# Two blocks joined, gathers first at the start of the experts, and the second batch's steps moved by one gate product

### What does this kernel compute?

```python
x = x + cross_attention(layernorm(x), ctx)        # 16 heads; the text part of the context and its image part (257 rows)
h = layernorm(x)                                  # the experts: 64, each token takes 8
w, idx = top_k(softmax(h @ gate.T), 8); w = w / sum(w)
g, u = h @ w_gate[e], h @ w_up[e]                 # (512 -> 192), for the rows of expert e
x = x + sum_k w[k] * ((silu(g) * u) @ w_down[e_k])
h = layernorm(x)                                  # the last stage, per batch of 256 tokens
s = h @ mem.T / sqrt(512); s = where(mask, s, -1e30)
x = x + softmax(s) @ mem                          # mem: the same context, 256 rows per batch
h = layernorm(x)
g, u = (h @ G.T) * gs, (h @ U.T) * us             # ternary weights, 512 -> 1408
x = x + ((silu(g) * u) @ D.T) * ds
```

### What does the change do?

It does the following:

- Experts and last stage become one block. Where the barrier was, each engine waits for the semaphore `s_over`, which the DMA queue's engine raises once the last `y` is stored. `Wdn` and `hT` now lie where the raw weights were.
- All eight results of batch 0 are added in the experts' part (`early` is `range(K)`); the sixteenth gather takes the first of the fifteen buffers again. The loads of mask, memory and scales follow directly behind the last store; `Wdn` is loaded once the last addition is done.
- At the start of the experts GpSimd issues two gathers before it copies the second list of indices. VectorE's low parts of the first weights wait for that copy, and the load of the fourth expert's weights waits for all four gathers.
- While batch 0's gate products run, the steps of batch 1 stand one gate product later (`late`), on all engines. For that, batch 0 is peeled off the loop. `norm_3(1)` on ScalarE comes behind the first Silu.
- Of batch 1's 16 additions, five come ahead of batch 0's maxima (two before), seven ahead of its read (seven before), two ahead of `low(0)` (two before) and two behind it (five before).

```diff
@@ -1155,13 +1152,12 @@
         poolI = Steps(nc, ctx, "m_poolI", ["idx"])
-        firsts, early = range(TPB), range(K - 1)
+        firsts, early = range(TPB), range(K)
...
@@ -1199,6 +1195,9 @@
             for u in range(2):
                 eng.sem_inc(s_y[u], 16)
+
+            for u in range(GB):
+                eng.wait_ge(s_g[u], 16)
...
@@ -1216,9 +1215,10 @@
                         stores(i)
                 else:
                     each_group(eng, begin, groups, stores)
+
             for u in range(2):
                 eng.wait_ge(s_y[u], groups * 32 + 16)
-            apart(eng, s_apart)
+            eng.sem_inc(s_over, 1)
...
@@ -1234,9 +1234,12 @@
                 apart(eng, s_apart)
...
             name(0, 0)
+            for u in range(2):
+                gather(0, u, 0)
             name(1, 1)
-            for u in range(GB):
+            for u in range(2, GB):
                 gather(0, u, 0)
             groups = used_groups(eng, endb)
...
@@ -1269,11 +1272,13 @@
                     n = k * TPB + i
                     if n >= AHEAD:
                         eng.wait_ge(s_early[n % AHEAD], n // AHEAD * 16)
-                        apart(eng, s_apart)
-                    eng.indirect_dma_start(raw_rows[n], None, y_dram, bass.IndirectOffsetOnAxis(ap=slot8[:, i, k:k + 1], axis=0)).then_inc(s_early[n % AHEAD], 16)
+                    if n >= len(raw_rows):
+                        m = n - len(raw_rows)
+                        dveE.wait(eng, 0, f"k{m // TPB}_{m % TPB}")
+                    apart(eng, s_apart)
+                    eng.indirect_dma_start(raw_rows[n % len(raw_rows)], None, y_dram, bass.IndirectOffsetOnAxis(ap=slot8[:, i, k:k + 1], axis=0)).then_inc(s_early[n % AHEAD], 16)
             for u in range(GB):
                 eng.wait_ge(s_g[u], (groups + 1) * 16)
-            apart(eng, s_apart)
...
@@ -1391,6 +1396,7 @@
                 last = eng.memset(ph[i][IB:P, P:2 * P], 0.0)
             last.then_inc(s_clear, 1)
             eng.tensor_copy(identr[:, :], ident[:, :]).then_inc(s_identr, 1)
+            poolI.wait(eng, 1, "idx")
             W.low_gu(eng, 0, 0)
...
@@ -1570,20 +1573,18 @@
         dveY = Steps(nc, ctx, "f_dveY", [n for i in TI for n in (f"s{i}", f"o{i}")])
...
         actC = Steps(nc, ctx, "f_actC", each("n", "x3T", "e", "pT") + each("n4_", "x4Th"))
         actG, actH = Steps(nc, ctx, "f_actG", [f"g{f}" for f in fs]), Steps(nc, ctx, "f_actH", [f"h{f}" for f in fs])
-        block = ctx.enter_context(nc.Block())
         def by_batch(eng, one):
-            with eng.Fori(0, B - 2) as b:
+
+            one(0, True, True, 1)
+            with eng.Fori(1, B - 2) as b:
                 one(b, True, True)
             one(B - 2, True, False)
             one(B - 1, False, False)
         @block.sync
         def _(eng):
-
-            for i in TI:
-                eng.wait_ge(s_g[i][K - 1], 16)
             for s in s_o:
...
             eng.dma_start(ds_[:, :], a["down_s"].unsqueeze(0).to_broadcast([P, D])).then_inc(s_s, 16)
-            dveA.wait(eng, 0, f"k{K - 1}_{TPB - 1}")
+            added.wait(eng, 0, f"k{K - 1}_{TPB - 1}")
+            apart(eng, s_apart)
             eng.dma_start(Wdn[:, :, :].rearrange("p f d -> p (f d)").bitcast(F32), ffn_d).then_inc(s_ffn, 16)
             peC.wait(eng, 0, f"r{TPB - 1}")
...
@@ -1648,7 +1650,7 @@
...
-            gather(0, places[-TPB:])
+            eng.wait_ge(s_over, 1)
             Chain(nc, ctx, "f_poolc", eng)(eng.memset(minus_half[:, :], -0.5))
...
@@ -1661,7 +1663,7 @@
                 n = 0
                 for f in fs:
                     low(b, f)
-                    if b < B - 1 and f == 7:
+                    if b < B - 1 and f == 7 + (b == 0):
...
             all_exact = eng.value_load(exact[0:1, 0:1], min_val=0, max_val=1)
             turn(0, "x4T", "n4_")
-            def gate_up(b, more, way):
+            def gate_up(b, more, way, late):
                 beside = {1: lambda: turn(b + 1, "x3T", "n"), 2: lambda: scores(b + 1), 4: lambda: turn_probs(b + 1), 6: lambda: read(b + 1)}
                 for f in fs:
-                    if more and f in beside:
-                        beside[f]()
+                    if more and f - late in beside:
+                        beside[f - late]()
...
@@ -1781,18 +1785,20 @@
...
             def add_expert(b, i, k):
                 t = b * TPB + i
...
@@ -1885,30 +1891,31 @@
                     add_expert(b, i, k)
-            eng.sem_inc(dveA.sem, TPB * (K - 1))
-            dveA.at = TPB * (K - 1)
-            add(0, adds[-TPB:])
+            for i in TI:
+                added.wait(eng, 0, f"k{K - 1}_{i}")
+            eng.sem_inc(dveA.sem, TPB * K)
+            dveA.at = TPB * K
             moments_a(0)
             scales_a(0)
             eng.wait_ge(s_m, 16)
             link(eng.tensor_reduce(valid[:, :], open8[:, :, :], axis=AX.X, op=ALU.max))
             negatives(0)
             find_odd()
-            add(1, adds[:2])
+            add(1, adds[:5])
             maxima(0)
             find_exact()
-            add(1, adds[2:9])
+            add(1, adds[5:12])
             read_in(0)
             moments_4(0)
             scales_4(0)
-            add(1, adds[9:11])
+            add(1, adds[12:14])
             low(0)
...
@@ -1919,8 +1926,8 @@
...
-                    if more and f in beside:
-                        beside[f](b + 1)
+                    if more and f - late in beside:
+                        beside[f - late](b + 1)
                     if more2:
                         add(b + 2, adds[n:n + ADDS.get(f, 0)])
                         n += ADDS.get(f, 0)
...
@@ -2002,8 +2009,10 @@
...
-                    if more and f in beside:
-                        beside[f](b + 1)
+                    if late and f == 0:
+                        norm_3(1)
+                    if more and f - late in beside:
+                        beside[f - late](b + 1)
                 high(b, FC - 1)
                 if more:
                     norm_4(b + 1)
...
```

More of the change, by code:

```diff
@@ L1043, with __init__ @@
 class ExpertWeights:
-    def __init__(self, nc, ctx, a):
+    def __init__(self, nc, ctx, both, a):
         sb = lambda name, shape, dt=F32: ctx.enter_context(nc.sbuf_tensor(name, shape, dt))
-        sem = lambda name: ctx.enter_context(nc.semaphore(name))
+        sem = lambda name: both.enter_context(nc.semaphore(name))
         self.a = a
@@ L1125, in norm_scales, with experts @@
     link(eng.scalar_tensor_tensor(lnp[:, :, 1], mv[:, :, 0], -1.0, lnp[:, :, 0], ALU.mult, ALU.mult))
[L1128 to L1135, removed]
+def experts(nc, block, ctx, h_dram, y_dram, W, Wgu, ffn_d, X, slot8, w8, spares, low_bits, s_ffn, s_over, blk_tok, endb, blk_tab, ident):
+    with ExitStack() as held_here:
+        sb = lambda name, shape, dt=F32: held_here.enter_context(nc.sbuf_tensor(name, shape, dt))
+        ps = lambda name, shape, dt=F32: held_here.enter_context(nc.psum_tensor(name, shape, dt))
         sem = lambda name: ctx.enter_context(nc.semaphore(name))
@@ L1450, in _ @@
             dveD.wait(eng, FC - 1, "words")
-            eng.tensor_tensor(low_bits[:, :], low_bits[:, :], held[:, WORDS, :].bitcast(I32), ALU.bitwise_or)
+            dveB.done(eng.tensor_tensor(low_bits[:, :], low_bits[:, :], held[:, WORDS, :].bitcast(I32), ALU.bitwise_or), "bits")
             dveE.start(eng)
@@ L1458, in _ @@
                         dveE.wait(eng, 0, f"k{k - 1}_{i}")
-                    dveE.done(eng.scalar_tensor_tensor(X[:, i, :], raw_rows[n], w8[:, i, k:k + 1], X[:, i, :], ALU.mult, ALU.add), f"k{k}_{i}")
+                    dveE.done(eng.scalar_tensor_tensor(X[:, i, :], raw_rows[n % len(raw_rows)], w8[:, i, k:k + 1], X[:, i, :], ALU.mult, ALU.add), f"k{k}_{i}")
         @block.scalar
@@ L1520, in _, with finish @@
             out(last, GB - 1, eng.snap(used * 32, min_val=T * K // P * 8, max_val=NBLK * 8))
-def finish(nc, a, out, y_dram, X, spares, spare, slot8, w8, Wgu, Wdn, ffn_d, low_bits, s_ffn, ident):
+        return dveE
+def finish(nc, block, ctx, a, out, y_dram, X, spares, spare, slot8, w8, Wgu, ffn_d, low_bits, s_ffn, s_over, added, ident):
     TI, fs, GUB = range(TPB), range(FC), 3
@@ L1535, in finish @@
     GATHERS = {1: 1, 2: 2, 3: 1, 4: 1, 5: 1, 6: 1, 7: 1}
-    with ExitStack() as ctx:
-        sb = lambda name, shape, dt=F32: ctx.enter_context(nc.sbuf_tensor(name, shape, dt))
-        ps = lambda name, shape, dt=F32: ctx.enter_context(nc.psum_tensor(name, shape, dt))
+    with ExitStack() as held_here:
+        sb = lambda name, shape, dt=F32: held_here.enter_context(nc.sbuf_tensor(name, shape, dt))
+        ps = lambda name, shape, dt=F32: held_here.enter_context(nc.psum_tensor(name, shape, dt))
         sem = lambda name: ctx.enter_context(nc.semaphore(name))
+        Wdn = sb("ffn_d", [P, FC, D], F32R)
+        hT = [sb(f"hT_{h}", [P, FC, S], F32R) for h in ("high", "low")]
         G = sb("G", [P, TPB, K, D])
@@ L1551, in finish @@
```

(32 more changed lines are left out.)

### Where does the old version spend its time?

One profiled execution on the slowest core, in us unless ns is written; L12 is line 12 of the kernel. 1 busy time (PEld: TensorE's weight loads), 2 busy tenths in 40 slices (PEclk: granted clock), 3 DMA queues, 4 the chain that ended last, 5 costly groups with the idle time before them and its releaser, 6 DMA issues. The chain is left out here.

```text
span 1559.7 us, 37577 instructions
## 1 busy us (share of the span) xinstructions
PE 1415.3 (91%) x8673; PEld 1194.8 (77%) x8674; DVE 1025.2 (66%) x2093; ACT 897.2 (58%) x2027; POOL 607.4 (39%) x698
## 2 busy tenths in 40 slices
PE   7999899999844999999999999999981689999998
PEld 5887666667723888888888989888871578888888
DVE  5555588876687686767677676666644566776742
ACT  4554598873365676666676666766641334444442
POOL 1223387861112322323332233323235476666422
PEclk9999799999955999999999999999995799999999
DMA  6221692001162688878877877777656554444200
GB/s 222 82 82 57 243 362 83 2 5 48 61 250 72 212 286 272 279 267 279 271 259 267 284 255 252 261 239 260 234 155 217 179 180 137 133 138 134 76 14 29
DMA packets 93285, 278.20 MB, mean 178 GB/s; under 512 B 12757, under 2 KB 12886, under 8 KB 92502
## 3 DMA queue, kind: packets, MB, share of 16 engines
q1 hardware_dynamic: 69526, 199.67, 36.8%
q0 software_dynamic: 23680, 77.61, 16.2%
HBM read 209.07 MB, written 76.81 MB: 183 GB/s over the span
## 5 line engine op out<-in xcount | busy, mean ns | idle before, releaser
L1235 POOL DMA_INDIRECT xg<-h_rows,idx x168 | 192.3, 1145 | 459.3 <-PE m_x L1287 451.4
L1302 PE MATMUL m_g<-wgu_high,bxTh 128*128 x660 | 235.6, 357 | 1.6 <-DVE bxTl L1373 1.4
L1302 PE MATMUL m_g<-wgu_low,bxTh 128*128 x660 | 223.4, 338 | 0.0
L1302 PE MATMUL m_g<-wgu_high,bxTl 128*128 x660 | 223.3, 338 | 0.0
L1739 PE MATMUL f_g<-x4T_high,ffn_gu 128*128 128x256 f32 x704 | 175.9, 292 | 9.8 <-DVE f_hid L1920 5.9
L1739 PE MATMUL f_g<-x4T_low,ffn_gu 128*128 128x256 f32 x704 | 168.9, 282 | 0.0
L1081 DVE TENSOR_TENSOR wgu_low<-raw_gu,wgu_high (+1 forms) x64 | 112.5, 1757 | 83.6 <-ACT wgu_high L1071 81.3
L1373 DVE TENSOR_TENSOR bxTl<-m_x,bxTh 128x512 fp32r<-128x512 f32 x166 | 114.6, 691 | 79.8 <-ACT bxTh L1469 66.1
L1487 ACT ACTIVATE y<-m_y 128x512 f32<-128x512 f32 x164 | 98.2, 599 | 104.9 <-PE m_y L1322 79.0
L1322 PE MATMUL m_y<-wd_high,hidTm 128*128 x328 | 143.9, 439 | 5.5 <-DVE hidTm L1387 3.6
L1739 PEld LDWEIGHTS f_g<-x4T_high,ffn_gu 128*128 128x128 f32 x704 | 134.7, 191 | 15.2 <-DVE f_hid L1920 7.6
(11 more groups left out here) (266 smaller groups left out, 3295.4 us busy)
## 6 DMA issues: line engine op xcount, KB each, us to landing
raw_gu<-in_exp_gu SPq DMA_DIRECT2D x64, 768.0 KB, 6.6
y_rows<-y SPq DMA_DIRECT2D x164, 256.0 KB
raw_d<-in_exp_d SPq DMA_DIRECT2D x64, 512.0 KB, 7.6
y_rows<-zero SPq DMA_DIRECT2D x64, 256.0 KB, 3.4
ffn_gu<-ffn_gu_words SPq DMA_DIRECT2D x1, 5632.0 KB, 22.6
raw_c<-in_ctxT SPq DMA_DIRECT2D x16, 256.0 KB, 2.6
X<-in_x SPq DMA_DIRECT2D x4, 1024.0 KB, 5.6
h_rows<-h SPq DMA_DIRECT2D x16, 256.0 KB, 2.0
```

Source lines behind the costliest of these rows:

```text
L1235: eng.indirect_dma_start(xg[:, u, :].bitcast(F32), None, h_dram, bass.IndirectOffsetOnAxis(ap=idx[half][:, u:u + 1], axis=0)).then_inc(s_g ...
L1302: m = eng.matmul(pg[u % 2][:, 0:2 * I], xT[l][:, u % 2, c, :], W.gu[r][:, buf * DC + c, :], start=c == 0 and n == 0, stop=c == DC - 1 and ...
```

### How fast was the old version?

| what | value |
|---|---|
| median of 3 runs | 1559.76 us (1558.67 to 1567.97) |
| the profiled execution: time, span | 1561.42 us, 1559.7 us |
| TensorE busy, VectorE, ScalarE, GpSimd | 91%, 66%, 58%, 39% |
| TensorE, 491 to 500 us and 500 to 520 us (start of the experts) | 0.00 and 16.63 us busy |
| TensorE, 1160 to 1187 us, granted clock | 4.95 us busy, 0.63 |
| TensorE, 1187 to 1225 us, granted clock | 15.08 us busy, 0.68 |
| TensorE, 1225 to 1270 us, granted clock | 35.01 us busy, 0.85 |
| TensorE, 1286 to 1328 us, granted clock | 41.40 us busy, 1.00 |
| first gate product of the experts (L1302) | 504.07 us |
| load of the fourth expert's weights issued (L1061) | 494.77 us |
| scores of batch 0 on TensorE (L1699) | 1199.18 us, 4.66 us long |
| maxima of batch 0 begin (L1823) | 1207.82 us |
| additions right ahead of batch 1's moments (L1791) | 5 from 1225.06 us, 3.39 us together |
| batch 1's norm turned on TensorE (L1690) | 1232.48 us, after 3.56 us of waiting for ScalarE |
| last of 16 gathers of batch 2 in a row (L1629) | 1250.31 us, 0.95 us long |

### What was predicted before the run?

The prediction took chains of waits around TensorE, not its work, to set the times at the change. It summed 4.8 + 12.4 - 2 = about 15 us sooner, so 1545 us, range 1539 to 1552.

### What happened to the run time?

About level: a run takes 0.25% less time than it did.

The changed kernel takes 1556.19 us in the median (1552.29 to 1561.68, 20 runs), the kernel before 1559.37 us (1553.54 to 1567.97, 20 runs). The ratio is 0.9975, 95% interval 0.9965 to 0.9985: 3.9 us faster (0.0025 x 1559), where 15 were forecast. The profiled execution took 1556.91 us, with a span of 1555.2 us.

A forecast was written before the change was run, and what follows sets the result against it.

The forecast's parts named there:

- 4.8 us from the start of the experts: Start of the experts: first gather's rows near 495.5, first gate product near 499.3 instead of 504.07, about 4.8 us, kept by the experts.
- 10.4 us from the joined block and its order of additions: Between experts and TensorE's resuming in batch 0's gate products: 6.4 + 4 + 2 us sooner, less perhaps 2 for the loads.
- 2 us for the loads: End of the experts: earlier loads share the DMA engines with the last gathers, costing perhaps 2 us.
- the move was put at next to nothing: Batch 0's gate products: the gate product put into TensorE's 3.56 us wait is worth little by itself.
- Moments 6.4 us sooner: Between the stages: two additions replacing the post-barrier ones start at 1183.9 and 1185.4; moments start near 1186.1 instead of 1192.49.
- Another 4 us, for the wait for the mask: Batch 0's maxima: without VectorE's 6.14 us mask wait, another 4 us, if five of batch 1's additions fit beside the scores.
- Two additions ahead of batch 1's moments, not five: 2 us: Ahead of batch 1's moments on VectorE: two additions stand right ahead instead of five, 2 us sooner.
- The products resume when GpSimd does; the filled wait becomes a longer one there: Batch 0's gate products on TensorE: resume with GpSimd, 12.4 us sooner; the filled 3.56 us wait lengthens the wait on GpSimd's gathers.

### Why the forecast of 15 us missed, and where 3.9 us came from

**The main cause.** The forecast was 4.8 us from the start of the experts and 10.4 us from the joined block and its order of additions, after 2 us for the loads; the move was put at next to nothing. Measured, the start gives about 5 us and the joined block about 4, and moving batch 1's steps by one gate product takes some 5 us back. With the start alone in the kernel before, the ratio is 0.9968 (5.0 us); with everything but the move it is 0.9943 (8.9 us); with the move it is 0.9975 (3.9 us). The price of the move is clear of the intervals (0.9927 to 0.996 without it, 0.9965 to 0.9985 with it). The 4 us are the difference of the first two ratios, whose intervals overlap a little (0.9953 to 0.9983 for the start alone). The joined block was not run by itself. In the traces it shows as 108.4 us from the experts' end to batch 1's first gate product with the move undone, after 113.5 in the kernel before and 110.9 with the start alone, so 2.5 to 5.1 us.

In the traces of the kernel before and the changed one, all that was forecast behind the experts, 10.4 us, came to 0.4 (113.5 to 113.1 us from the experts' end to batch 1's first gate product). Missing are 1.0 us at the moments, 3.0 at the maxima, 1.3 in GpSimd's 16 gathers, 2.0 until TensorE resumes and 2.8 from there on, each told below. (The experts' end is VectorE's `low_bits` step. Moments are mean and variance for the norm of a batch, on VectorE; the deviations are GpSimd's step of the same norm; maxima are those of the softmax, on VectorE; the first low part is GpSimd's first `hT_low`.)

**The start of the experts: right.** 4.8 us were forecast from two gathers going first, ahead of the weight load and of VectorE's low parts. The first gather took 1.23 us instead of 3.59, and the first gate product came 4.4 us sooner after the routing's end (9.63 us instead of 14.00). Put alone into the kernel before, it gave 5.0 us. The trace shows gathers lengthened beside VectorE's low parts, which are subtractions of two tiles: 3.59 us before, and in the changed kernel 2.48 us for the third one, which now meets them, against 0.95 for the second and the fourth. The Trainium skill, "SBUF — State Buffer", in its box on the "DVE blocks DMA" trap under "SBUF: two separate sides", says that while VectorE runs an operation in a 2-port mode, GpSimd is kept from the port pair that they share and can't write the descriptors of a DMA that it issues. The lengthening is of that kind; that it comes from the port, no run here shows.

**"Moments 6.4 us sooner", less 2 us for the loads: the loads were mis-sized.** From the experts' end to the last of 14 additions it takes 16.1 us in the kernel before (13.7 and 14.4 in two other kernels with the old joint); to the last of 16, 21.7 us in the changed one. With the loads held back until these additions were done it took 17.6. So the loads cost 4.1 us (2.9 to 4.3 against all kernels with early loads) and not 2, and two additional rows at the forecast 1.5 us each are in line with the rest. Moments came 22.8 us after the experts' end instead of 26.2: 3.4 us sooner, and only 1.1 and 1.7 us sooner than in those two kernels.

**"Another 4 us, for the wait for the mask": not there.** VectorE's wait of 6.14 us for the mask is gone, yet from moments to maxima it takes 14.30 us after 15.33 before, and 14.4 and 14.5 in the two other kernels with the old joint. The maxima do begin right behind the scores, as the forecast wanted (0.11 us), but the scores end 14.2 us after the moments and not 11.4 us as before. A step was overlooked: four gathers of batch 1 stand ahead of batch 0's deviations on GpSimd, and in the joined block they wait for batch 0's last addition (first one at 1185.28, 4.28 us idle). The deviations follow moments by 5.4 us instead of 2.3, at 1190.05, and norm and scores with them. Besides, the five additions fill VectorE until 1198.89, just when the scores end (1198.85). With these gathers freed from that wait the deviations ran 5.3 us sooner and maxima only 1.9, as the additions then wait for their rows. So two limits stood behind the mask.

**"Two additions ahead of batch 1's moments, not five: 2 us": right.** From batch 0's maxima to GpSimd's deviations of batch 1 it takes 20.26 us instead of 22.35. The 16 gathers behind them then took 21.2 us instead of 19.9, so that 0.8 us of it was left at the first low part (42.67 us after the maxima instead of 43.46). In all five kernels with the move or most of it the gathers took 20.8 to 21.2 us, in the three without it 19.9 to 20.4; the cause was not examined.

**"The products resume when GpSimd does; the filled wait becomes a longer one there": the step that failed.** It took the moved steps as harmless. On VectorE batch 1's maxima, and on ScalarE its exponentials, used to run at the second gate product, while GpSimd issued its 16 gathers; moved to the third, they stand behind the `f_hid` that waits for those gathers' end. TensorE therefore resumed 3.39 us after GpSimd's first low part (1241.63 to 1245.02) instead of 1.38 us, had the probabilities still to turn, and waited 11.92 us instead of 5.92. With the move undone it resumed 1.37 us after it, and batch 1's first gate product came 72.27 us after batch 0's maxima instead of 76.01. With only maxima and exponentials put back it resumed 1.37 us after it as well, and that gate product came 70.85 us after the maxima. By the trace these two are most of what the move costs; by the times that is not settled, as that last kernel gained 1.9 us over the changed one and stays 3.1 us behind the one with the move undone, both within the intervals.

**After the long wait the clock is low for longer.** TensorE resumes at a granted clock of 0.50, the 1.2 GHz level. In the kernel before, after a wait of 5.92 us, it was at that level for the first 3 us and at 1.00 half a microsecond later; in the changed kernel, after 11.92 us, for the first 5.5 us:

```profile
1256.16:1257.66 1.50, 1.50 (x5) 0.62 (x4) 0.32 (x1) 0.78 (x2) 1.17 (x3) 1.00 0.33 76
```

```profile
1248.52:1250.02 1.50, 1.50 (x9) 1.50 (x8) 1.45 (x3) 0.62 (x2) 1.24 (x1) 0.50 0.00 0
```

(busy time by stretch, 3.5 to 5.0 us after TensorE resumed, in the kernel before and the changed one; the third number from the end is the granted clock.) The two kernels with waits of 5.9 us had some 3 us at the lower level, the six with waits of 8.0 to 12.9 us had 4 to 6 us; among these six it did not grow with the wait (5.3 us after 7.99, 4.2 after 9.26, 4.6 after 12.92). From resume to batch 1's first gate product it takes 27.12 us before, 29.04 with the move undone and 29.95 in the changed kernel, where 0.8 us of turned probabilities are in it too. Half of the longer time at the lower level is about 1.1 us of the 1.9 with the move undone (an estimate: (5.3 - 3.1) / 2, as a product takes 0.21 us from start to start there and 0.12 at the upper one); the rest was not traced. With the move undone GpSimd's first low part came 1.6 us sooner after batch 0's maxima than before (41.86 us against 43.46), and the 1.9 us behind it took that back.

**What stays open.** The move alone, put into the kernel before, lengthens the same stretch by 5.7 us in its trace (71.96 to 77.65), but the times show 1.0006 (0.9991 to 1.002), and its profiled execution was 5.3 us slower than its median. So it is not shown that the move costs 5 us in the kernel before too. In the changed kernel trace and times agree on the size of its cost: 4.8 us from the experts' end to batch 1's first gate product in the traces (113.13 against 108.38), and 5.0 us in the times. Open is also how much of the joined block's 4 us lies where it was sought: ahead of the experts, where nothing was changed, its five kernels reached the routing's last step at 487.9 to 488.8 us, the three with the old joint at 490.1 to 492.5.

### What carries over to other kernels?

Before moving a step later to fill a wait, look at what the in-order engines that feed it do next: a step that ran during another engine's long job may land behind the end of that job. When a wait is taken away (the mask here), list all that ends within a microsecond or two of it, as the next limit is often close. Loads moved up to where an engine idles are not free if the data on the critical path come through the same DMA engines. When a change has several parts, run each part away from it: here one part took back as much as another gave, and the total alone showed neither.

### What was not expected of the hardware?

Six loads of together about 1.5 MB, issued behind each other within 3.1 us, held back indirect gathers of 256 KB so that GpSimd waited up to 3.28 us for a single landing; with the loads held back, it issued the same gathers 1.2 to 1.7 us apart. The Trainium skill, "DMA: Bandwidth & Descriptors", says in the paragraph on arbitration under "Queues, rings and completion order" that each DMA engine takes turns between the queue rows that have work, a packet at a time. The trace agrees in that neither went first: a gather issued at 1167.62 landed after 7.3 us, and the load of the mask, issued at 1167.87, after 7.2 us.
